# Experts of a graph-attention and mixture layer: one signal split in two, two small steps a pair later

## The edit

The semaphore that told of both high parts of a unit becomes two: one after ScalarE's upward copy, one after its downward copy. VectorE waits for the first alone. GpSimd waits for the second ahead of dn_lo, and for the first only where it does up_lo itself. TensorE issues the bring-back of an expert's second row tile one pair later (i == 1 for i == 0), and VectorE takes it at i == 2, ahead of the low part of the next expert's output, for i == 1. ScalarE copies the turned one-hot matrix at i == 2 for i == 1.

```diff
@@ VectorE
             def split_lo(u):
-                dve.wait_ge(w_hi_ok, u + 1)
+                dve.wait_ge(up_hi_ok, u + 1)
...
-                for p in range(PAIRS + PPE + 2):
+                for p in range(PAIRS + PPE + 3):
                     e, i = p // PPE, p % PPE
-                    if i == 2 and e >= 1:
+                    if i in (0, 2) and e >= 2:
+                        take_back(e - 2, i // 2)
+                    if i == 2 and 1 <= e <= E:
                         output_low(e - 1)
-                    if i <= 1 and e >= 2:
-                        take_back(e - 2, i)
@@ GpSimd
             def split_lo(u):
-                pool.wait_ge(w_hi_ok, u + 1)
                 uh, ul, dh, dl = places(u)
                 if u in ON_POOL:
+                    pool.wait_ge(up_hi_ok, u + 1)
                     nc.gpsimd.tensor_tensor(ul, raw_at(u)[:, 0:WUP], uh.bitcast(F32), ALU.subtract).then_inc(up_lo_pool, 1)
+                pool.wait_ge(dn_hi_ok, u + 1)
                 nc.gpsimd.tensor_tensor(dl, raw_at(u)[:, WUP:], dh.bitcast(F32), ALU.subtract).then_inc(dn_lo_ok, 1)
@@ ScalarE
-                nc.scalar.copy(uh, raw_at(u)[:, 0:WUP])
-                nc.scalar.copy(dh, raw_at(u)[:, WUP:]).then_inc(w_hi_ok, 1)
+                nc.scalar.copy(uh, raw_at(u)[:, 0:WUP]).then_inc(up_hi_ok, 1)
+                nc.scalar.copy(dh, raw_at(u)[:, WUP:]).then_inc(dn_hi_ok, 1)
...
-                        if i == 1:
+                        if i == 2:
                             keep_ohT(e)
@@ TensorE
                     if p < PAIRS and i == 3 and e >= 1:
                         bring_back(e - 1, 0)
-                    if i == 0 and e >= 2:
+                    if i == 1 and e >= 2:
                         bring_back(e - 2, 1)
```

More of the change, by code:

```diff
@@ L287, in build @@
         XL_ok = sem("XL_ok")
-        w_hi_ok = sem("w_hi_ok")
+        up_hi_ok = sem("up_hi_ok")
+        dn_hi_ok = sem("dn_hi_ok")
         up_lo_ok = sem("up_lo_ok")
```

## The computation

```python
x = x + gnn(layernorm(x), adj)                 # attention over a 2048 x 2048 graph, 16 heads
# experts: 8, hidden 1024, the best 2 of 8 for each row
scores = einsum('bsd,ed->bse', x, Wg)
topk_scores, topk_idx = top_k(scores, 2)
gating = sum(one_hot(topk_idx, 8) * softmax(topk_scores)[..., None], axis=-2)
h1 = einsum('bsd,ehd->bseh', x, W1)            # upward
h2 = einsum('bsd,ehd->bseh', x, W2)            # upward
expert_out = einsum('bseh,edh->bsed', silu(h1) * h2, W3)   # downward
y = einsum('bse,bsed->bsd', gating, expert_out)
x = x + y                                       # the layernorm of x is what the experts read
```

## The kernel as it stood

| | |
|---|---|
| median of 3 executions | 408.23 us (404.72 to 410.8) |
| the profiled execution | 411.06 us |
| its span, slowest core | 409.3 us (cores: 398.6 to 409.3) |
| TensorE matmul busy | 332.4 us, 81% |
| VectorE busy | 325.7 us, 80% |
| ScalarE busy | 253.3 us, 62% |
| GpSimd busy | 183.3 us, 45% |
| experts on the trace | about 225 us to the end |
| loads of expert weights | 64 x 768 KB, 6.7 us from issue to landing (median) |
| chain of work that ended last | VectorE 37%, DMA 23%, TensorE 18%, GpSimd 9% |

### One profiled run, no edit

One profiled execution on the slowest core, in us unless ns is written; L12 is line 12 of the kernel. 1 busy time (PEld: TensorE's weight loads), 2 busy tenths in 40 slices (PEclk: granted clock), 3 DMA queues, 4 the chain that ended last, 5 costly groups with the idle time before them and its releaser, 6 DMA issues.

```text
span 409.3 us, 5804 instructions; the slowest of 8 cores (398.6 to 409.3 us)
## 1 busy us (share of the span) xinstructions
PE 332.4 (81%) x2011; PEld 268.1 (66%) x2011; DVE 325.7 (80%) x587; ACT 253.3 (62%) x456; POOL 183.3 (45%) x146
## 2 busy tenths in 40 slices
PE   0499999299995588999314999889798989988994
PEld 0485998289894477846104887768577767766773
DVE  3698699999999999996996657497767968768843
ACT  1287266677765898871424356676777766767730
POOL 1443044500000002230593249678778777886840
PEclk9989999779999899978755799999999999999999
DMA  7937200000000038500654318999999999999901
GB/s 193 300 125 54 40 2 0 0 14 14 14 27 3 15 90 220 165 0 15 212 168 145 116 61 262 290 269 275 289 294 285 267 293 291 264 310 279 303 16 58
DMA packets 18644, 61.81 MB, mean 151 GB/s; under 512 B 4257, under 2 KB 6321, under 8 KB 18610
## 3 DMA queue, kind: packets, MB, share of 16 engines
q1 hardware_dynamic: 16498, 60.86, 49.7%
q0 software_dynamic: 2112, 0.52, 2.0%
HBM read 62.41 MB, written 0.54 MB: 154 GB/s over the span
## 4 chain that ended last, share of the span: by engine, by line
DVE 37%; DMA 23%; PE 18%; POOL 9%; issue 8%; ACT 4%; SPq 0%; DVEq 0%; ACTq 0%
DMA w_raw<-ffn_w 21%; POOL dn_lo L974 9%; DVE mask L522 6%; DVE mask L527 5%; DVE uvf L497 5%; DVE uvr L507 3%; DVE uvf L496 3%; PE bank L1425 3%; DVE uv L514 2%; DMA xall<-x 2%; PE bank L1173 2%; PE bank L1174 2%; PE bank L1175 2%; ACT dn_hi L1033 2%; PE bank L1251 2%
## 5 line engine op out<-in xcount | busy, mean ns | idle before, releaser
L974 POOL TENSOR_TENSOR dn_lo<-w_raw,dn_hi 128x512 fp32r<-128x512 f32 x64 | 134.4, 2110 | 58.4 <-ACT dn_hi L1033 58.0
L585 DVE TENSOR_TENSOR up_lo<-w_raw,up_hi 128x1024 fp32r<-128x1024 f32 x60 | 82.8, 1387 | 39.9 <-ACT dn_hi L1033 39.6
L1032 ACT CAST up_hi<-w_raw 128x1024 fp32r<-128x1024 f32 x64 | 67.4, 1053 | 41.7 <-DMA w_raw<-ffn_w 41.2
L1220 PE MATMUL bank<-uv,mask 128*128 128x198 bf16 x512 | 56.8, 259 | 20.0 <-DVE mask L527 11.1
L1016 ACT ACTIVATE mask<-s_bc,s_big 128x256 fp8e5<-128x256 f32 x160 | 67.2, 497 | 3.2 <-PE bank L1220 2.4
L1220 PEld LDWEIGHTS bank<-uv,mask 128*128 128x128 fp8e5 x512 | 47.0, 101 | 33.1 <-DVE sums L534 11.4
L1173 PE MATMUL bank<-up_hi,Xe_hi 128*128 128x512 f32 x128 | 52.0, 407 | 8.1 <-DVE up_lo L585 8.0
L1175 PE MATMUL bank<-up_hi,Xe_lo 128*128 128x512 f32 x128 | 50.8, 397 | 0.0
L1174 PE MATMUL bank<-up_lo,Xe_hi 128*128 128x512 f32 x128 | 50.7, 396 | 0.0
L955 POOL TENSOR_TENSOR av<-av,sums 128x264 f32<-128x264 f32 x2 | 1.5, 742 | 86.3 <-DVE sums L534 86.3
L1033 ACT CAST dn_hi<-w_raw 128x512 fp32r<-128x512 f32 x64 | 39.7, 620 | 0.0
(11 more groups left out here) (179 smaller groups left out, 685.1 us busy)
## 6 DMA issues: line engine op xcount, KB each, us to landing
w_raw<-ffn_w SPq DMA_DIRECT2D x64, 768.0 KB, 6.7
xall<-x SPq DMA_DIRECT2D x3, 1024.0 KB, 15.3
s_bc<-s_rows SPq DMA_DIRECT2D x16, 128.0 KB, 3.9
xall<-x SPq DMA_DIRECT2D x2, 512.0 KB, 5.7
w_seqT<-W_seqT SPq DMA_DIRECT2D x1, 1024.0 KB, 12.2
w_seq<-W_seq SPq DMA_DIRECT2D x1, 1024.0 KB, 17.9
w_out<-W_out SPq DMA_DIRECT2D x1, 1024.0 KB
adj<-adjT POOLq DMA_DIRECT2D x4, 128.0 KB, 5.2
```

Of the source, the lines that this page charges most:

```text
L585: nc.vector.tensor_tensor(ul, raw_at(u)[:, 0:WUP], uh.bitcast(F32), ALU.subtract).then_inc(up_lo_ok, 1)
L974: nc.gpsimd.tensor_tensor(dl, raw_at(u)[:, WUP:], dh.bitcast(F32), ALU.subtract).then_inc(dn_lo_ok, 1)
L1032: nc.scalar.copy(uh, raw_at(u)[:, 0:WUP])
L1220: last = mm(bank[h % 2][:, t * PARTS * Q2:(t + 1) * PARTS * Q2], mask[:, n % RING, k, t * P:(t + 1) * P], uv[:, j, h, :], start=(j == 0 an ...
```

## Measured

The edit saved 0.92% of the run time.

| | before | with the change |
|---|---|---|
| median of 12 executions | 408.23 us | 404.28 us |
| ratio, 95% interval | | 0.9908 (0.9879 to 0.9938) |
| the profiled execution | 411.06 us | 403.81 us |
| its spans by core | 398.6 to 409.3 us | 395.8 to 402.1 us |
| GpSimd busy, slowest core | 183.3 us | 163.9 us |

The kernel is 0.9% faster, about 3.8 us. The medians are over all executions; the ratio leaves out those in which the cores of one die were granted a lower clock and took longer (three with the change, one before).

The account below looks back on a forecast made before the run. The prediction took weight transfers to set the experts' pace, with DMA engines busy 0.94 of the stretch. From 408.2 us it took 2.7 for earlier refills, other terms cancelling or counting nothing: 405.5 us, range 401 to 409.5.

Parts of the forecast that it names:

- 405.5 us, in a range of 401 to 409.5, most likely within 2%: Whole kernel's predicted time; chances 0.10 faster by over 2%, 0.86 within 2%, 0.04 slower by over 2%.
- up_lo and dn_lo, started on one signal, hold each other up: Experts' low parts: dn_lo's 2.33 us median against 1.29 best is nearly up_lo's 1.22; halving the overlap ends dn_lo up to 0.6 earlier.
- Because VectorE reads the same buffer: Experts' raw buffers: GpSimd's dn_lo was said to be held up while VectorE's up_lo reads the same buffer.
- Up to 0.62 us a round, at most 8 us: Ring of four raw buffers: 52 transfers are 13 rounds, each up to 0.62 us shorter, so at most 8 us.
- A third of it comes back, -2.7 us: Weight loads: most of an earlier refill only waits longer in the queue, so a third was counted, -2.7 us.
- The DMA engines are idle only 6%, so at most 9 us: Experts, about 240 to 392 us: DMA idle share of 6% bounds the gain at 9 us of the 152.
- Behind the last landing, 0.6 us sooner for up_lo, and as much lost to the moved addition: Kernel's end: up_lo starts 0.6 us earlier, against a VectorE addition of about the same size ahead of the last output.
- The moved steps bring nothing: Bring-back and one-hot copy, moved in mid-stage, relieve engines with slack: counted as nothing.
- The other side: no transfer comes earlier, 410 us: Shared memory gives no more, earlier subtractions only disturb GpSimd's, and the end addition comes on top: 410 us; no separate chance given.

## Review

### Why the prediction was right, and where its sizes were off

The main cause of the outcome: the upward signal alone, without the moved steps, gives a ratio of 0.9901; with it both low parts of a unit are done 3.75 us after its first copy begins instead of 4.23 (moved steps alone, old signal, ratio 1.0003) or 4.18 (kernel before), so its raw buffer is refilled sooner, and the loads, which set the pace of the experts, come every 2.58 us instead of 2.65.

In what follows the turnaround of a unit is the time from the start of its first high copy to the end of the later of its two low parts, and the landing the time of its load from issue to arrival. The stage runs from the first gather matmul to the first copy of the last unit, the tail from there to the end. All are means over the eight cores, from one profiled execution of each kernel; the old signal is taken from the run with the moved steps alone, which timed like the kernel before, as the profiled execution of the kernel before lay 2.8 us above its median.

- *405.5 us, in a range of 401 to 409.5, most likely within 2%.* The time is 404.28 us, the ratio 0.9908: held. Two of its sizes were off in opposite directions, so some of the nearness is luck.
- *up_lo and dn_lo, started on one signal, hold each other up; started 0.6 us apart, dn_lo ends up to 0.6 us sooner.* The hold-up is right. dn_lo fell from 2.33 to 1.82 us at the median, and to 1.30 us in a run that kept up_lo of the same unit out of its way. The Trainium skill, page "SBUF — State Buffer", section "Who interferes with whom", has the rule: a VectorE instruction with two inputs in SBUF contends with a GpSimd instruction that reads SBUF, since its second input comes through the read interface that the two share; the lock is exclusive, and the order of issue decides who blocks. The traces agree: a subtraction that comes second takes its own time and nearly what is left of the first (1.81 us for a dn_lo of 1.29 that started 0.67 us ahead of up_lo's end; 1.47 for an up_lo of 1.23 that started 0.39 us ahead of dn_lo's end). But the end of dn_lo came only 0.21 us sooner on the mean (3.58 us after the first copy begins for 3.79): the other part of the gain is up_lo's.
- *Because VectorE reads the same buffer.* Wrong in this detail. With dn_lo kept behind up_lo of its own unit, up_lo of the next unit, in another buffer, still took 1.87 us beside it. The hold-up does not need a common buffer.
- *Up to 0.62 us a round, at most 8 us.* Too large as a size. The turnaround fell by 0.45 us (4.23 to 3.78), 5.8 us in 13 rounds. The step took dn_lo to be always the last; with the old signal up_lo freed the buffer in 133 of 384 units, mostly after being held up by a dn_lo that had come first, and with the change in 58. up_lo ends 0.67 us sooner (3.47 to 2.80).
- *A third of it comes back, -2.7 us, as most of an earlier refill only waits longer in the queue.* Under-sized, and the third was worked out from no row. The stage became 3.6 us shorter (158.5 to 154.9), six tenths of the 5.8. Some was lost in the queue, but not most: the landing grew from 6.15 to 6.31 us, by 0.16 for the 0.45. These shares are rough: in the profiled execution of the kernel before the stage was 161.2 us and the landing 6.32 already.
- *The DMA engines are idle only 6%, so at most 9 us.* The bound was not reached, but the busy share is a poor measure of what is left. From 260 to 360 us the mean of the eight cores was 293 GB/s at a share of 0.92 before, 294 at 0.89 with dn_lo kept behind up_lo, and 306 at 0.94 with the change. The Trainium skill, "Perfetto Trace Analysis", section "Identifying the Most-Contended Engine", advises to judge DMA by its throughput and not by occupancy, which it calls misleading with 16 engines; these rows agree.
- *Behind the last landing, 0.6 us sooner for up_lo, and as much lost to the moved addition.* Half right: the new signals without the moved steps made the tail 0.5 us shorter (18.4 to 17.9), the moved steps cost about 0.1, so 0.4 us were left where none was counted. Stage and tail make 4.0 us, against about 3.8 measured.
- *The moved steps bring nothing.* Right: alone they give 1.0003 (0.9976 to 1.0030).
- *The other side: no transfer comes earlier, 410 us.* Did not come; transfers came every 2.58 us instead of 2.65, on the mean of all eight cores.

A rival reading of the gain was that TensorE gets up_lo sooner: from 240 us on its matmuls waited for up_lo, on the mean of the eight cores, 4.3 us before and 3.4 with the change. With ScalarE's downward copy first, up_lo was as late as before the change (3.48 us after the first copy), and the ratio was still 0.9896. With dn_lo kept behind up_lo, up_lo was as early as with the change (2.76), and the ratio was 0.9994. Not the cause. Nor is it dn_lo reaching TensorE sooner: on no core of any of the six kernels does the trace show a matmul that waited for dn_lo by more than 0.15 us. Nor is it the time that the two engines lose to each other: with dn_lo kept behind up_lo GpSimd was busy 137 us, the least of all, without a gain.

What stays open is how much of a still shorter turnaround would come back. At 3.48 us, with the downward copy first, the loads came every 2.57 us, hardly closer than at 3.75 (2.58), the landing being 0.12 us longer; but ScalarE was also 0.16 us later to take a landed unit there, and the two were not separated. TensorE may be the next limit: its matmuls fill 97% of the time from 260 to 360 us with the change (93% before, mean of the eight cores), and it holds 28% of the chain of work that ended last, for 18%, while DMA holds 19% for 23%. No run took work off TensorE to test this. Nor does the time follow the turnaround in proportion: at 4.18 us (before), 4.23 (moved steps alone, 1.0003) and 4.40 (dn_lo kept behind up_lo, 0.9994) the kernels took the same, the landing being shorter where the turnaround was longer (6.32, 6.15 and 6.06 us).

### What to carry to other kernels

Where transfers go round a ring of buffers, add up one round: landing, turnaround, signals. The time per transfer is that sum over the number of buffers, and a shorter turnaround pays as far as the landing does not grow by as much (here 0.16 us for 0.45). The turnaround ends with the later of its readers, so shortening one of two engines can bring nothing (dn_lo at 1.30 us, ratio 0.9994) if the other, or its wait, then ends last. If a VectorE operation with two inputs in SBUF and a GpSimd operation that reads SBUF are let go by one signal, look at their minimum and median: a median near the sum of the two minima (2.33 us here, for 1.29 and 1.21) is one standing behind the other. Giving each its own signal, in the order in which its data is ready, cost nothing here that the time shows.

### What the runs showed of the hardware that was not expected

- An instruction that is held up by the other engine is shown as a longer instruction, not as idle time before it: dn_lo of 1.29 us is recorded with 2.33. On the mean of the eight cores GpSimd was busy 176 us before, 166 with the change and 137 with dn_lo kept behind up_lo, for the same work, so some 39 us of the first were such waiting.
- It goes both ways: beside an earlier dn_lo, VectorE's up_lo takes up to 2.3 us for its 1.23.
- VectorE's subtractions and multiplications with an operand in PSUM did not hold GpSimd up: in the run with dn_lo kept behind up_lo, 51 dn_lo that ran beside two or three of these and no up_lo had a median of 1.30 us and took 1.31 at most.
- With the DMA engines busy for 0.92 of the time, the rate still rose by 4%, from 293 to 306 GB/s, at a share of 0.94; 294 GB/s went with a share of 0.89 in another run (means of the eight cores, 260 to 360 us).
